# An attention and expert kernel on one core: keys expanded by ScalarE, probabilities divided by GpSimd, heads' output copied out earlier

## Chip, cores and metric

The kernel runs on one core of a Trainium2 chip. The metric is the device time of one execution in microseconds (us); less is better. Engines are TensorE (PE; its weight loads PEld), VectorE (DVE), ScalarE (ACT), GpSimd (POOL), and SyncE (SP), which only issues DMAs.

## What is computed

64 clips of 62 frame pairs, model width 256, all in float32:

```
h = layernorm(tanh(pair @ Wd.T + bd) @ Wp.T + bp)              # "hidden", then "y"
z = norm(h); q = z @ Wq; lat = (z @ Wk + z @ Wv) @ W_down      # latent of 64
k, v = lat @ W_up_k, lat @ W_up_v                              # 16 heads of 16
s = clip(q k / 16) * decay;  h += softmax(s) v @ Wo
z = norm(h); u = sigmoid(z @ Wu + bu)                          # "logit", gate
h += sum over i = 1..ceil(4u) of (u / i) * (relu(z @ W1[e_i] + b1) @ W2[e_i] + b2)
```

## The kernel before

A tile is two clips (128 partitions, 124 rows used), 32 tiles, two to a pair. Each fp32 product is three matmuls (`split_product`, L975 to L977) of a high part, rounded by ScalarE's copy, and a low part, a subtraction on VectorE or, where no PSUM is read, on GpSimd.

The work is a pipeline of 40 steps, written out by hand as one function `step(s)` per engine. Engines run in parallel, but each works through its own list in order; semaphores tie them, and a wait stops everything behind it on that engine. In step s tile n3 = s-3 gets its values v, n4 its scores and softmax, n5 its transposed probabilities, heads' output and output product, n6 the second turn and its gate logit. The four hidden groups of a pair (`hidden`, `hidden_lo`) and the y sums (`front_end`, `y_center`, `y_norm`, `y_scale`) run ahead: four groups and two y tiles a step before step 7, two groups (turned[0], turned[3]) and one y tile from then on, until the x pairs end in step 23 and the y tiles in step 26. Odd steps also split an x pair (`split_x`, ScalarE L572, GpSimd L466) and make latent, keys and queries of a pair; even steps turn the normalised xn of a pair (TensorE L1113). From step 8 units of the experts are mixed in: two a step (ua, ud), from step 29 ("dense") four. After step 39 only experts are left.

The softmax of a tile crosses the engines: scores on TensorE (L1084), clip on VectorE (L865), decay on GpSimd (L520), row maximum and shift on VectorE (L901, L905), exponential on ScalarE (L685), row sum, reciprocal and product with it on VectorE (L912, L918, L920), and one step later eight transposes on TensorE (L1121), copies to pT (L669), the value product (L1147), the copies oT_hi (ScalarE L688) and oT_lo (VectorE L915), and the output product (`ps_at`, L1180).

Keys and queries use one PSUM bank: the key product (L1132), copied by ScalarE to k_cp (L675); then the query product, copied to q_sb (L704). In each step GpSimd expands the keys of one tile (L486): four copies of the keys, each multiplied by a 0/1 mask that keeps one head in four, so that one matmul gives four heads' scores.

The logit (L893, a product and sum in one instruction on VectorE) reads xn2 and wu_b, both in SBUF. `y_bank` gives all y sums before tile 12 PSUM bank 0, so a y sum waits until the one before is centred (L999). `add_output` (L796) adds a finished expert sum from PSUM to the rows; TensorE's next expert sum into that bank waits for it (L1046). VectorE's order in an even step before step 29 is clip, x2_lo, xnT_lo, logit, fh_lo(ua), maximum, shift, add_output, row sum, oT_lo, reciprocal, product, y_center, the output's sum and its statistics, y_scale, xn2, gate weights, fh_lo(ud). In an odd step lat_lo takes the place of xnT_lo, no add_output runs, and statistics and scaling of xn (L944 to L953) stand at the end, about fh_lo(ud). GpSimd's order is x_lo, decay, early y_norm, expansion and hidden_lo, late y_norm, root of h1, root of h0, hidden_lo.

## Time and profile before

| | before |
|---|---|
| time, median of 3 runs | 1240.84 us (1235.59 to 1242.6) |
| the profiled execution's own time | 1237.54 us |
| its span, first to last instruction | 1235.7 us |
| TensorE busy, mean granted clock | 1097.7 us, 0.945 |
| VectorE, ScalarE, GpSimd busy | 736.9, 573.9, 324.1 us |

The clock is given as a share of 2.4 GHz; at any moment it is 2.4 or 1.2 GHz, so 0.90 is a mean of both. In a row of a timeline the number in square brackets is the time for which the engine stood idle before, and what ended it. Times of rows count from the start of the span. Where instructions overlap on an engine, its next one starts some 0.1 us before the end shown.

### The profile page before, as it was taken

The page shows a single profiled execution, that of the slowest core. Times are in us where ns is not written, and L with a number is a line of the kernel's source. Part 1 is how long each engine was busy: PE and PEld are TensorE (multiplying, and loading weights), DVE is VectorE, ACT ScalarE, POOL GpSimd, SP SyncE. Part 2 cuts the span into 40 slices and gives each one's busy share as a digit, 9 for nine tenths or more (in the row PEclk, how much of TensorE's full clock was granted, in tenths as well). Part 3 has the DMA queues.
Part 4 walks back from the last instruction along what each step waited for, and adds up shares of the span by engine and source line. Part 5 has one row for each costly group of instructions (what it writes and reads, how often), then busy time and mean ns, then how long its engine had stood idle before and what let it go on. Part 6 is the DMA issues. An engine that isn't in the chain of part 4 may idle for free.

```text
span 1235.7 us, 21829 instructions
## 1 busy us (share of the span) xinstructions
PE 1097.7 (89%) x8856; PEld 1015.8 (82%) x8856; DVE 736.9 (60%) x1343; ACT 573.9 (46%) x1159; POOL 324.1 (26%) x353
## 2 busy tenths in 40 slices
PE   4777788798889887876899899999999999999997
PEld 4776687787778777775898899999999999999997
DVE  2456577877777787876788843232456465333433
ACT  3453544445444544435455554444444444444443
POOL 3476453544344434325332100100000000000000
PEclk8988888999899888988899999999999999999999
DMA  5101110111011100030210112122111111021311
GB/s 167 63 17 68 34 34 1 34 34 34 1 34 34 34 1 18 17 136 18 85 34 19 33 34 67 34 66 102 66 34 34 66 34 54 23 90 50 93 58 33
DMA packets 29367, 58.47 MB, mean 47 GB/s; under 512 B 3410, under 2 KB 19540, under 8 KB 28244
## 3 DMA queue, kind: packets, MB, share of 16 engines
q1 hardware_dynamic: 29268, 57.09, 14.3%
q8 instruction: 70, 1.15, 0.4%
q14 instruction: 29, 0.24, 0.1%
HBM read 44.89 MB, written 12.19 MB: 46 GB/s over the span
## 4 chain that ended last, share of the span: by engine, by line
PE 65%; DVE 17%; POOL 6%; issue 5%; ACT 5%; DMA 0%; SPq 0%; DVEq 0%; ACTq 0%; POOLq 0%
PE psum L975 21%; PE psum L976 20%; PE psum L977 20%; DVE probs L905 3%; DVE row_max L901 2%; POOL probs L520 2%; DVE xn L893 2%; POOL x_lo L466 2%; DVE row_sum L912 2%; ACT probs L685 2%; DVE xn L953 1%; DVE probs L865 1%; DVE resid L796 1%; PE psum L1147 1%; DVE fh_lo L785 1%
## 5 line engine op out<-in xcount | busy, mean ns | idle before, releaser
L785 DVE TENSOR_TENSOR fh_lo<-psum,fh_hi 128x496 fp32r<-128x496 f32 x256 | 172.2, 673 | 313.1 <-ACT fh_hi L623 313.1
L975 PE MATMUL psum<-we_hi,fh_hi 128*128 128x256 f32 x1024 | 298.3, 291 | 47.0 <-DVE resid L796 43.2
L977 PE MATMUL psum<-we_hi,fh_lo 128*128 128x256 f32 x1024 | 296.5, 290 | 0.0
L976 PE MATMUL psum<-we_lo,fh_hi 128*128 128x256 f32 x1024 | 296.3, 289 | 0.0
L975 PEld LDWEIGHTS psum<-we_hi,fh_hi 128*128 128x128 f32 x1024 | 200.9, 196 | 57.7 <-issue 50.4
L975 PE MATMUL psum<-x_hi,we_hi 128*128 128x248 f32 (+1 forms) x688 | 234.5, 341 | 0.3 <-DVE fh_lo L785 0.3
L976 PE MATMUL psum<-x_lo,we_hi 128*128 128x248 f32 (+1 forms) x688 | 231.5, 336 | 0.0
L977 PE MATMUL psum<-x_hi,we_lo 128*128 128x248 f32 (+1 forms) x688 | 230.6, 335 | 0.0
L619 ACT ACTIVATE psum<-psum,b1T 128x496 f32<-128x496 f32 x168 | 108.9, 648 | 244.5 <-PE psum L977 244.5
L976 PEld LDWEIGHTS psum<-we_lo,fh_hi 128*128 128x128 f32 x1024 | 201.6, 197 | 6.0
L977 PEld LDWEIGHTS psum<-we_hi,fh_lo 128*128 128x128 f32 x1024 | 202.6, 198 | 0.0
L623 ACT ACTIVATE fh_hi<-psum 128x496 fp32r<-128x496 f32 x256 | 150.4, 588 | 8.2
L617 ACT ACTIVATE psum<-psum,b1T 128x248 f32<-128x248 f32 x176 | 70.5, 440 | 175.9 <-PE psum L977 175.8
L977 PEld LDWEIGHTS psum<-x_hi,we_lo 128*128 128x128 f32 x688 | 133.0, 193 | 13.0
L975 PEld LDWEIGHTS psum<-x_hi,we_hi 128*128 128x128 f32 x688 | 134.2, 195 | 6.9 <-DVE fh_lo L785 0.5
L976 PEld LDWEIGHTS psum<-x_lo,we_hi 128*128 128x128 f32 x688 | 133.9, 195 | 6.2
L498 POOL TENSOR_TENSOR we_lo<-we_raw,we_hi 128x512 fp32r<-128x512 f32 x24 | 31.0, 1301 | 308.1 <-ACT we_hi L631 308.1
L975 PE MATMUL psum<-x_hi,wdT_hi 128*128 128x248 f32 x256 | 75.4, 295 | 17.9 <-POOL x_lo L466 11.7
L520 POOL TENSOR_TENSOR probs<-probs,decay 128x992 f32<-128x992 f32 x32 | 76.3, 2384 | 44.0 <-DVE probs L865 43.9
L976 PE MATMUL psum<-x_lo,wdT_hi 128*128 128x248 f32 x256 | 74.2, 290 | 0.0
L977 PE MATMUL psum<-x_hi,wdT_lo 128*128 128x248 f32 x256 | 73.9, 289 | 0.0
L685 ACT ACTIVATE probs<-probs 128x992 f32<-128x992 f32 x32 | 33.1, 1034 | 79.4 <-DVE probs L905 79.4
(138 smaller groups left out, 1938.0 us busy)
## 6 DMA issues: line engine op xcount, KB each, us to landing
x_hi<-x_spill SPq DMA_DIRECT2D x21, 496.0 KB, 3.5
x_lo<-x_spill SPq DMA_DIRECT2D x21, 496.0 KB, 4.4
x_raw<-in_xT_dram SPq DMA_DIRECT2D x16, 496.0 KB, 3.4
we_raw<-in_w_dram SPq DMA_DIRECT2D x6, 1024.0 KB, 7.5
x_spill<-x_hi SPq DMA_DIRECT2D x16, 248.0 KB, 2.5
x_spill<-x_lo SPq DMA_DIRECT2D x16, 248.0 KB, 2.7
out_dram<-resid SPq DMA_DIRECT2D x16, 192.0 KB
resid<-in_w_dram SPq DMA_DIRECT2D x2, 1024.0 KB, 6.7
```

Source lines behind the costliest of these rows:

```text
L466: nc.gpsimd.tensor_tensor(x_lo[:, :, :].rearrange("p k c -> p (k c)"), x_raw[:, :, :].rearrange("p k c -> p (k c)"), x_hi[:, :, :].rearran ...
L498: nc.gpsimd.tensor_tensor(we_lo[e % 2][:, part(i)], we_raw[:, part(i)], we_hi[e % 2][:, part(i)].bitcast(F32), ALU.subtract).then_inc(we_l ...
L520: nc.gpsimd.tensor_tensor(probs[:, n4 % 2, :, 0:S], probs[:, n4 % 2, :, 0:S], decay[:, :].unsqueeze(1).broadcast_to([P, HEADS, S]), ALU.mu ...
L617: last = nc.scalar.activation(ps_f(i)[:, PC * g:PC * (g + 1)], ps_f(i)[:, PC * g:PC * (g + 1)], ACT.Relu, bias=b1T[:, col:col + 1])
L619: last = nc.scalar.activation(ps_f(i), ps_f(i), ACT.Relu, bias=b1T[:, col:col + 1])
L623: nc.scalar.activation(fh_hi[:, i % SLOTS, :, 0:S], ps_f_clips(i), ACT.Copy).then_inc(f_hi_ok, 1)
L685: nc.scalar.activation(probs[:, n4 % 2, :, 0:S], probs[:, n4 % 2, :, 0:S], ACT.Exp).then_inc(exp_ok, 1)
L785: nc.vector.tensor_tensor(fh_lo[:, i % SLOTS, :, 0:S], ps_f_clips(i), fh_hi[:, i % SLOTS, :, 0:S].bitcast(F32), ALU.subtract).then_inc(f_l ...
L905: nc.vector.tensor_tensor(probs[:, n4 % 2, :, 0:S], probs[:, n4 % 2, :, 0:S], row_max[:, :].unsqueeze(2).broadcast_to([P, HEADS, S]), ALU. ...
L975: nc.tensor.matmul(dst, lhs_hi, rhs_hi, start=first, stop=False)
L976: nc.tensor.matmul(dst, lhs_hi, rhs_lo, start=False, stop=False)
L977: return nc.tensor.matmul(dst, lhs_lo, rhs_hi, start=False, stop=last)
```

## The change

The keys' mask moves to ScalarE: four copies from PSUM, each with a mask column as its per-partition scale, write k_exp for both tiles of a pair; k_cp and GpSimd's two expansions go. Query and key product change places on TensorE. The product with the reciprocal row sum moves from VectorE to GpSimd, between its first two hidden_lo, and TensorE's transposes wait for it (`scaled`). On VectorE oT_lo goes ahead of the row sum and the logit goes from the first third of the step to behind y_scale. The y sums of tiles 1, 3, 5 and 7 use PSUM bank 7, so that up to tile 7 only the one before the last need be centred. The regrouping of the value product's loop changes no instruction.

```diff
--- before.py
+++ after.py
@@ -99,7 +99,7 @@
 def y_bank(t):
-    return 0 if t < 2 * (FAST - 1) else 5
+    return 5 if t >= 2 * (FAST - 1) else 7 if t % 2 and t < 8 else 0
@@ -217,8 +217,7 @@
         q_sb = sb("q_sb", [P, KD, 4, HALF], stack=pa)
-        k_cp = sb("k_cp", [P, 2, KD, ROWS], stack=pa)
-        k_exp = sb("k_exp", [P, 2 * KD, HPQ, S], stack=pa)
+        k_exp = sb("k_exp", [P, KD, 4, HPQ, S], stack=pa)
         v_bd = sb("v_bd", [P, 2, HEADS // 2, 2, 2, DH], stack=pa)
@@ -480,14 +480,6 @@
-            def expand_k(n):
-                pool.wait_ge(k_cp_ok, n // 2 + 1)
-                after(pool, sc_sum, n)
-                nc.gpsimd.tensor_tensor(k_exp[:, :, :, :],
-                                        k_cp[:, n % 2, :, :].rearrange("p m (b t) -> p (m b) t", b=2).unsqueeze(2).broadcast_to([P, 2 * KD, HPQ, S]),
-                                        headmask[:, :].unsqueeze(1).unsqueeze(3).broadcast_to([P, 2 * KD, HPQ, S]),
-                                        ALU.mult).then_inc(k_exp_ok, 1)
-
             def split_we0(i):
@@ -499,7 +491,7 @@
             def step(s):
-                n3, n4, n5 = s - 3, s - 4, s - 5
+                n4, n5 = s - 4, s - 5
                 turned = turned_groups(s)
@@ -522,12 +514,12 @@
                         y_norm(t)
-                if s % 2 == 0 and tile_in(n3):
-                    expand_k(n3)
                 if s:
                     hidden_lo(turned[0])
-                if s % 2 and tile_in(n3):
-                    expand_k(n3)
+                if tile_in(n4):
+                    pool.wait_ge(inv_ok, n4 + 1)
+                    nc.gpsimd.tensor_tensor(probs[:, n4 % 2, :, 0:S], probs[:, n4 % 2, :, 0:S],
+                                            row_inv[:, :].unsqueeze(2).broadcast_to([P, HEADS, S]), ALU.mult).then_inc(scaled, 1)
                 hidden_lo(turned[1])
@@ -668,12 +660,10 @@
                     last.then_inc(pT_ok, 1)
-                p = lat_pair(s)
-                if p is not None:
-                    act.wait_ge(k_sum, p + 1)
-                    after(act, k_exp_ok, 2 * p)
-                    nc.scalar.activation(k_cp[:, :, :, :].rearrange("p j m c -> p m j c"),
-                                         ps_qk.rearrange("p m (j c) -> p m j c", j=2), ACT.Copy).then_inc(k_cp_ok, 1)
+                if lat_pair(s) is not None:
+                    act.wait_ge(q_sum, lat_pair(s) + 1)
+                    after(act, sc_sum, min(n4 + 1, TILES))
+                    nc.scalar.activation(q_sb[:, :, :, 0:S], ps_qk.rearrange("p m (b t) -> p m b t", t=S), ACT.Copy).then_inc(q_ok, 1)
                 if s == 0:
@@ -682,9 +672,10 @@
                     act.wait_ge(shift_ok, n4 + 1)
-                    nc.scalar.activation(probs[:, n4 % 2, :, 0:S], probs[:, n4 % 2, :, 0:S], ACT.Exp).then_inc(exp_ok, 1)
+                    nc.scalar.activation(probs[:, n4 % 2, :, 0:S], probs[:, n4 % 2, :, 0:S], ACT.Exp).then_inc(probs_ok, 1)
                 if tile_in(n5):
                     act.wait_ge(pv_sum, n5 + 1)
+                    after(act, at_sum, n5)
                     nc.scalar.activation(oT_hi[:, :, :], ps_oT, ACT.Copy).then_inc(oT_hi_ok, 1)
@@ -700,8 +691,13 @@
                 if lat_pair(s) is not None:
-                    act.wait_ge(q_sum, lat_pair(s) + 1)
-                    nc.scalar.activation(q_sb[:, :, :, 0:S], ps_qk.rearrange("p m (b t) -> p m b t", t=S), ACT.Copy).then_inc(q_ok, 1)
+                    act.wait_ge(k_sum, lat_pair(s) + 1)
+                    if s == 3:
+                        act.wait_ge(ld_small, 16 * 6)
+                    for h in range(HPQ):
+                        last = nc.scalar.activation(k_exp[:, :, :, h, :].rearrange("p m b t -> p (m b) t"),
+                                                    ps_qk.rearrange("p m (b t) -> p (m b) t", t=S), ACT.Copy, scale=headmask[:, h:h + 1])
+                    last.then_inc(k_exp_ok, 1)
                 ffn_hidden(uc)
@@ -881,17 +877,6 @@
                                             xnT_hi[:, :, :].rearrange("p k (b t) -> p k b t", t=S).bitcast(F32), ALU.subtract).then_inc(xnT_lo_ok, 1)
-                if tile_in(n6):
-                    if n6 == 0:
-                        dve.wait_ge(ld_small, 16 * 6)
-                        nc.vector.tensor_scalar(neg_bu[:, :], neg_bu[:, :], -1.0, None, ALU.mult).then_inc(bu_ok, 1)
-                    col = n6 % TPC
-                    if n6 % 2 == 0:
-                        after(dve, g_exp, n6 // 2 - 1)
-                    dve.wait_ge(xn2_ok, n6 + 1)
-                    dve.wait_ge(xn2_turned, n6 + 1)
-                    nc.vector.tensor_tensor_reduce(xn2[:, :], xn2[:, :], wu_b[:, :], 1.0, 0.0, ALU.mult, ALU.add,
-                                                   logit[:, col:col + 1]).then_inc(logit_ok, 1)
                 y_center(y0)
@@ -907,18 +892,15 @@
                     add_output((s - 10) // 2)
-                if tile_in(n4):
-                    dve.wait_ge(exp_ok, n4 + 1)
-                    nc.vector.tensor_reduce(row_sum[:, :], probs[:, n4 % 2, :, 0:S], AX.X, ALU.add).then_inc(sum_ok, 1)
                 if tile_in(n5):
...
                 if tile_in(n4):
+                    dve.wait_ge(probs_ok, n4 + 1)
+                    nc.vector.tensor_reduce(row_sum[:, :], probs[:, n4 % 2, :, 0:S], AX.X, ALU.add).then_inc(sum_ok, 1)
                     dve.wait_ge(sum_ok, n4 + 1)
+                    after(dve, scaled, n4)
                     nc.vector.reciprocal(row_inv[:, :], row_sum[:, :]).then_inc(inv_ok, 1)
-                    dve.wait_ge(inv_ok, n4 + 1)
-                    nc.vector.tensor_tensor(probs[:, n4 % 2, :, 0:S], probs[:, n4 % 2, :, 0:S], row_inv[:, :].unsqueeze(2).broadcast_to([P, HEADS, S]),
-                                            ALU.mult).then_inc(probs_ok, 1)
                 if s >= DENSE:
@@ -930,8 +912,20 @@
                 y_scale(ym)
+                if tile_in(n6):
+                    if n6 == 0:
+                        dve.wait_ge(ld_small, 16 * 6)
+                        nc.vector.tensor_scalar(neg_bu[:, :], neg_bu[:, :], -1.0, None, ALU.mult).then_inc(bu_ok, 1)
+                    col = n6 % TPC
+                    if n6 % 2 == 0:
+                        after(dve, g_exp, n6 // 2 - 1)
+                    dve.wait_ge(xn2_ok, n6 + 1)
+                    dve.wait_ge(xn2_turned, n6 + 1)
+                    nc.vector.tensor_tensor_reduce(xn2[:, :], xn2[:, :], wu_b[:, :], 1.0, 0.0, ALU.mult, ALU.add,
+                                                   logit[:, col:col + 1]).then_inc(logit_ok, 1)
                 if tile_in(n5):
                     dve.wait_ge(h1_rstd_ok, n5 + 1)
+                    after(dve, logit_ok, n5)
                     nc.vector.tensor_scalar(xn2[:, :], tile_rows(n5), h1_mv[:, 0:1], h1_rstd[:, 0:1],
@@ -996,7 +990,7 @@
                 pe.wait_ge(hT_lo_ok, KF * (p + 1))
-                after(pe, y_cent, t)
+                after(pe, y_cent, t - 1 if t < 8 else t)
                 if y_bank(t) == 5:
@@ -1075,7 +1069,7 @@
                     pe.wait_ge(q_ok, n4 // 2 + 1)
-                    pe.wait_ge(k_exp_ok, n4 + 1)
+                    pe.wait_ge(k_exp_ok, n4 // 2 + 1)
                     after(pe, pT_ok, n5)
@@ -1083,7 +1077,7 @@
                                                         q_sb[rows, m, 2 * (n4 % 2) + clip, :],
-                                                        k_exp[rows, 2 * m + clip, :, :].rearrange("p h k -> p (h k)"), start=True, stop=True)
+                                                        k_exp[rows, m, 2 * (n4 % 2) + clip, :, :].rearrange("p h k -> p (h k)"), start=True, stop=True)
                     last.then_inc(sc_sum, 1)
@@ -1105,7 +1099,7 @@
                     pe.wait_ge(xn_ok, 2 * p + 2)
-                    after(pe, q_ok, p)
+                    after(pe, k_exp_ok, p)
                     if p == 0:
@@ -1115,7 +1109,7 @@
                 if tile_in(n5):
-                    pe.wait_ge(probs_ok, n5 + 1)
+                    pe.wait_ge(scaled, n5 + 1)
                     after(pe, clip_ok, min(n4 + 1, TILES))
@@ -1126,12 +1120,12 @@
                     if p == 0:
-                        pe.wait_ge(wup_lo_ok, 2)
+                        pe.wait_ge(wq_lo_ok, 1)
                     for m in range(KD):
-                        for i, t in enumerate((lat_hi, lat_lo)):
-                            last = nc.tensor.matmul(ps_qk[:, m, :].rearrange("p (b t) -> p b t", t=S), wupk2[:, m * P:(m + 1) * P], t[:, :, 0:S],
-                                                    start=(i == 0), stop=(i == 1))
-                    last.then_inc(k_sum, 1)
+                        for k in range(KD):
+                            last = split_product(ps_qk[:, m, :], wq_hi[:, k, m * P:(m + 1) * P], wq_lo[:, k, m * P:(m + 1) * P],
+                                                 xnT_hi[:, k, :], xnT_lo[:, k, :], k == 0, k == KD - 1)
+                    last.then_inc(q_sum, 1)
                 hidden(turned[0], y_before(s + 1) if s == FAST else y_before(s))
@@ -1141,12 +1135,10 @@
                         for clip in range(2):
+                            cols = slice(HALF * clip, HALF * (clip + 1))
                             for j in range(HEADS // 4):
-                                odd, hp = divmod(j, 2)
-                                h = 4 * odd + 2 * m + hp
-                                last = nc.tensor.matmul(ps_oT[32 * j:32 * (j + 1), m, HALF * clip:HALF * (clip + 1)],
-                                                        v_bd[:, n5 % 2, 4 * m + j, clip, :, :].rearrange("p e d -> p (e d)"),
-                                                        pT[:, h, HALF * clip:HALF * (clip + 1)], start=True, stop=True)
+                                last = nc.tensor.matmul(ps_oT[32 * j:32 * (j + 1), m, cols], v_bd[:, n5 % 2, 4 * m + j, clip, :, :].rearrange("p e d -> p (e d)"),
+                                                        pT[:, 4 * (j // 2) + 2 * m + j % 2, cols], start=True, stop=True)
                     last.then_inc(pv_sum, 1)
@@ -1157,19 +1149,19 @@
                     last.then_inc(v_sum, 1)
+                p = lat_pair(s)
+                if p is not None:
+                    pe.wait_ge(q_ok, p + 1)
+                    if p == 0:
+                        pe.wait_ge(wup_lo_ok, 2)
+                    for m in range(KD):
+                        for i, t in enumerate((lat_hi, lat_lo)):
+                            last = nc.tensor.matmul(ps_qk[:, m, :].rearrange("p (b t) -> p b t", t=S), wupk2[:, m * P:(m + 1) * P], t[:, :, 0:S],
+                                                    start=(i == 0), stop=(i == 1))
+                    last.then_inc(k_sum, 1)
                 hidden(turned[1], 0)
...
                     second_layer(ua)
-                p = lat_pair(s)
-                if p is not None:
-                    pe.wait_ge(k_cp_ok, p + 1)
-                    if p == 0:
-                        pe.wait_ge(wq_lo_ok, 1)
-                    for m in range(KD):
-                        for k in range(KD):
-                            last = split_product(ps_qk[:, m, :], wq_hi[:, k, m * P:(m + 1) * P], wq_lo[:, k, m * P:(m + 1) * P],
-                                                 xnT_hi[:, k, :], xnT_lo[:, k, :], k == 0, k == KD - 1)
-                    last.then_inc(q_sum, 1)
                 front_end(ym, turned[0] + 1 if turned[0] is not None else GROUPS)
...
                 if tile_in(n5):
```

## Rows read from the trace of the kernel before

**Rows 1.** Busy time by stretch: us, then each engine's, TensorE's granted clock, DMA
```profile
215.50:500.00 284.50, 241.15 (x2275) 224.58 (x2272) 221.19 (x392) 133.30 (x305) 124.04 (x133) 0.90 0.08 25
...
700.00:1235.70 535.70, 527.32 (x3558) 487.84 (x3557) 232.83 (x446) 245.77 (x418) 22.13 (x20) 1.00 0.17 54
```

**Rows 2.** Waits of TensorE, 215.5 to 500 us: total, times, longest
```profile
PE psum L975 <- DVE resid L796: 26.3, 7, 3.8
PE psum L975 <- DVE oT_lo L915: 13.3, 7, 1.9
```

**Rows 3.** The chain that ended last: start, us, what
```profile
215.51 1.02 ACT x_hi L572
...
338.15 1.02 ACT x_hi L572
...
460.71 1.02 ACT x_hi L572
```

**Rows 4.** VectorE's timeline, odd step; the row at 114.73 is from step 6
```profile
114.73 0.45 DVE L893 CUSTOM_DVE_ANT_0 xn<-xn,wu_b 128x256 f32<-128x256 f32 x1
...
298.69 1.70 DVE L893 CUSTOM_DVE_ANT_0 xn<-xn,wu_b 128x256 f32<-128x256 f32 x1
...
303.85 2.74 DVE L905 TENSOR_TENSOR probs<-probs,row_max 128x992 f32<-128x992 f32 x1
...
309.40 1.19 DVE L920 TENSOR_TENSOR probs<-probs,row_inv 128x992 f32<-128x992 f32 x1
...
316.67 1.14 DVE L953 TENSOR_SCALAR xn<-resid,h_mv,h_rstd 128x256 f32<-128x256 f32 x2
```

**Rows 5.** GpSimd's timeline, the same pair of steps
```profile
300.06 2.53 POOL L520 TENSOR_TENSOR probs<-probs,decay 128x992 f32<-128x992 f32 x1
...
303.69 1.84 POOL L486 TENSOR_TENSOR k_exp<-k_cp,headmask 128x992 f32<-128x992 f32 x1
...
311.23 0.19 POOL L471 TENSOR_TENSOR y_ve<-y_mv,eps 128x1 f32<-128x1 f32 x1 [5.69 <-DVE y_mv L830]
...
323.26 0.66 POOL L480 TENSOR_TENSOR hT_lo<-hT,hT_hi 128x248 fp32r<-128x248 f32 x1
```

**Rows 6.** VectorE's timeline, even step
```profile
319.77 1.83 DVE L893 CUSTOM_DVE_ANT_0 xn<-xn,wu_b 128x256 f32<-128x256 f32 x1
...
323.32 1.65 DVE L905 TENSOR_TENSOR probs<-probs,row_max 128x992 f32<-128x992 f32 x1
324.89 0.86 DVE L796 SCALAR_TENSOR_TENSOR resid<-psum,w_gate,resid 128x256 f32<-128x256 f32 x2
```

**Rows 7.** TensorE's timeline, the same pair of steps
```profile
309.26 0.39 PE L975 MATMUL psum<-wo_hi,oT_hi 128*128 128x256 f32 x1 [1.91 <-DVE oT_lo L915]
...
310.90 0.41 PE L975 MATMUL psum<-we_hi,fh_hi 128*128 128x256 f32 x1
...
325.90 0.55 PE L975 MATMUL psum<-we_hi,fh_hi 128*128 128x256 f32 x1 [3.77 <-DVE resid L796]
```

**Rows 8.** ScalarE: two groups of the page, then two timeline rows
```profile
L619 ACT ACTIVATE psum<-psum,b1T 128x496 f32<-128x496 f32 x168 | 108.9, 648 | 244.5 <-PE psum L977 244.5
...
L623 ACT ACTIVATE fh_hi<-psum 128x496 fp32r<-128x496 f32 x256 | 150.4, 588 | 8.2
...
314.63 0.80 ACT L617 ACTIVATE psum<-psum,b1T 128x248 f32<-128x248 f32 x2 [5.08 <-PE psum L977]
...
633.01 0.80 ACT L617 ACTIVATE psum<-psum,b1T 128x248 f32<-128x248 f32 x2 [0.55 <-PE psum L977]
```

**Rows 9.** Early steps: timelines of TensorE (two rows) and VectorE
```profile
27.41 0.55 PE L1008 MATMUL psum<-bias,ones 128*128 128x256 f32 x1 [1.44 <-DVE resid L838]
...
104.77 0.58 PE L975 MATMUL psum<-wo_hi,oT_hi 128*128 128x256 f32 x1 [4.78 <-DVE oT_lo L915]
...
98.91 2.09 DVE L846 SCALAR_TENSOR_TENSOR resid<-resid,y_rstd,beta_b 128x256 f32<-128x256 f32 x1
```

**Rows 10.** TensorE's timeline, a dense step
```profile
615.65 0.36 PE L975 MATMUL psum<-we_hi,fh_hi 128*128 128x256 f32 x1 [1.29 <-DVE resid L796]
```

5 lines of the change are left out of this document (3 added, 2 removed).

## Prediction

> **What bounds the kernel now.** I read the stages first, then TensorE's waits, then the chain that ended last, then one pair of steps engine by engine. After 700 us TensorE is busy 527 of 536 us, and no line of that part is edited. In the 284.5 us from 215.5 on it is busy only 241 us at a mean granted clock of 0.90 [rows 1]. Its waits there are two: 26.3 us, seven times, for the accumulation on VectorE (L796, named resid), and 13.3 us, seven times, for oT_lo (L915) [rows 2]. Seven pairs of steps lie in that window, so this is 3.8 and 1.9 us a pair. The chain returns to the same place, ScalarE's x_hi, at 215.51 and 460.71 us, six pairs apart [rows 3]: 40.9 us a pair. Two gaps and the 1.2 GHz stretches behind them are what can be won.
>
> **The odd step** (297 to 317 us). The shift L905 starts at 303.85 and takes 2.74 us, in other steps 1.19; GpSimd's expansion of the keys started at 303.69 and took 1.84, so it ended at 305.53, and 305.53 plus 1.1 is 306.6, the end of the shift [rows 4, 5]. VectorE stood still behind GpSimd. The logit L893 does the same: 0.45 us where it slips in between two of GpSimd's instructions, 1.70 and 1.83 us where GpSimd is in the middle of an x_lo or the decay [rows 4, 6]. Then follow the exponential, the row sum and oT_lo, and TensorE starts the output product at 309.26 after 1.91 us idle; 1.6 us later its matmuls take 0.41 us instead of 0.28, the 1.2 GHz level [rows 7].
>
> **The even step** (317 to 338 us). The second gap ends at 325.90, after 3.77 us, and TensorE is at the low level when it resumes [rows 7]. L796 (324.89) stood behind the logit (1.83 us), the row maximum and the shift (1.65, held by a hidden_lo that began at 323.26) on VectorE's own queue [rows 5, 6].
>
> **The change, part by part.**
> *Keys by ScalarE.* Out: one copy of 0.6 us and two GpSimd expansions a pair. In: four copies with a pointer scale, from PSUM. No such row exists; a 128x496 PSUM activation with a pointer bias is 0.648, a plain one 0.588 [rows 8], so 2.4 to 2.6 us, net 2.0 on ScalarE per odd step. Cover: ScalarE idles 5.08 us right behind, before its next ReLU [rows 8]. Where the cover is thin, in a late odd step, 0.55 us [rows 8], that ReLU would come up to 1.5 us late, less the 1.5 us by which the shift frees ScalarE's exponential ahead of it: zero. In step 3 hidden group 2 stands behind them with no cover: +1.2.
> The shift loses its blocker: 2.74 to 1.19, -1.55 in odd steps. A hidden_lo may now start in the same instant; that would give 0.6 back.
> *Query product before key product.* Same matmuls, swapped; hidden and the value product run 0.9 us later in odd steps, inside the 1.9 us gap. Zero.
> *oT_lo ahead of the row sum.* It needs ScalarE's oT_hi, right behind the exponential. With the shift 1.55 and the row sum 1.1 earlier, oT_lo is out at about 306.8 (305.05, the exponential's 1.05, the two copies' 0.7), before TensorE finishes the y sum ahead of it (309.26 less 1.91, so 307.35). The gap of 1.91 goes, and so should the 1.2 GHz stretch behind it. TensorE is then 3.5 us ahead at the end of the step, but this is not won: it next needs xn (L953), which VectorE writes.
> *Division by GpSimd.* Out: 1.19 us on VectorE [rows 4]. In: a 128x992 product with a broadcast operand, as the decay, 2.3 to 2.5 us [rows 5]. Behind it in GpSimd's queue stand hidden_lo, the y normalisation and both layer norm roots. The y root was asked for at 311.23; now VectorE asks at 308.6 and the division holds GpSimd from 307.9 to 310.2: +1.6. TensorE asks for the divided tile a step later, free.
> *Logit moved behind the y scale.* There GpSimd runs only roots of 0.2 to 0.7 us, so it costs 0.45, +0.4 in the odd step.
> So xn in the odd step moves by: shift -1.55, division off VectorE -1.1, y root behind the division +1.6, logit +0.4, GpSimd's 0.7 us idle between the y root and the h root gone -0.7, and fh_lo no longer in front of xn, since TensorE is early, -0.6: **-1.95**. It ended at 317.8 [rows 4].
> Even step: the logit leaves the path, but fh_lo behind it was ready only 0.2 us before the logit ended, so -0.2; the shift 1.65 to 1.19, -0.45: -0.65. Together -2.6 a pair. Against it: TensorE now idles some 2.3 us in front of xn instead of 0.5. Both gaps of before were followed by the 1.2 GHz level [rows 7]. If this one is too, the turn and the first layer (16 matmuls, 0.1 us more each) cost +1.6: -1.0 a pair. The bounds are -2.6 and -1.0; since the gap is near the 1.91 us one, after which the low level came only 1.6 us into the work, I take the middle, **-1.8**.
> Page rule beside it: the Trainium skill, "TensorE: Matmul & The Clock Gate", section "HAM oscillation — how this bites in real kernels", has a waiting TensorE fall to half rate and start the next burst cold; by it alone the pair would give the 1.0, not the 1.8, and the sum below would be 6.4 us smaller.
> *y sums in two banks, steps 1 to 4.* TensorE waited 1.44 us for the centring [rows 9], and 1.35 in each later one of these steps. -2.8 in steps 1 and 2. In steps 3 and 4 the saving is given back: the key copies (+1.2), and the division of 2.4 us in front of three hidden_lo: -0.5 for both.
>
> **The sum.** Steps 1 to 4: -3.3. Steps 5 to 8: the y scale held 2.09 us by an expansion falls to 0.48, and the 4.78 us gap before the output product shrinks with it [rows 9]: -1.5 a step, -6. Steps 9 to 24, eight pairs: -14.4. Steps 25 to 28, whose we_lo splits stay: -0.7 each, -2.8. Dense steps 29 to 35: the one gap of a pair is 1.29 us, again in front of L796 [rows 10]; with the product on VectorE gone (-1.1) and the logit moved it goes in three even steps: -4. Sum -30.5: the profiled execution's 1237.5 becomes 1207. The median of the runs is 3.3 above that execution, so the forecast is **1210 us**. (A measurement of this kernel can tell about 0.5%, 6 us, from no change.)
>
> **Rivals.**
> *A. Forecast*, 1196 to 1224: -17 to -45; 0.60.
> *B. The clock takes the gain.* Low level in every even step (-1.0 a pair, -8), half of the early gain (-5), dense steps unchanged, -2 elsewhere: 1226. For it: both gaps of before had a low stretch. Against: the new gap follows the longest unbroken work. 0.19.
> *C. The division hides nothing* and the kernel gets slower. Place: GpSimd's queue. Point of decision: whether xn of the odd step still ends by 317.8. If hidden_lo lands in the shift (+0.6), and h root and logit take turns behind the division (+1.3), the odd step wins nothing; with the low clock the even step costs +1.0: +8 over eight pairs; in steps 4 to 6 three hidden_lo stand behind the division, 2.4 each, +7: 1256. Against: y root demand lies only 0.7 us behind the division's start. 0.10.
> The Trainium skill, "Perfetto Trace Analysis", section "Optimizing Scalar/DVE Operations", warns that shifting work between VectorE and GpSimd may not help, for they share an SBUF read port. That is case C's direction.
> *D. The gaps move, not the length*: the even step's unbroken run of TensorE from 325.90 and the x_hi behind it at 338.15 [rows 3, 7] set the pair, and the earlier start is lost before them; or ScalarE's copies cost 1 us each and meet the ReLU. 1238 to 1242; 0.11.
>
> **How the numbers follow.** Forecast 1210. The range 1195 to 1236 holds nearly all of A and B and leaves out C and D (0.21). Faster by over 0.5%: A and nearly all of B, 0.79. Within 0.5%: D, 0.11. Slower: C, 0.10.
>
> **What would show it.** Right: L905 at 1.2 us in odd steps; TensorE's wait for oT_lo gone in odd steps; its wait for xn grown to 2 to 3 us; its wait for L796 3.3 us or less; GpSimd's division 2.3 to 2.5 us; key copies 0.60 to 0.65 us; pair period 38.3 to 39.9. Wrong: xn ending no earlier behind the decay, a row sum or y scale waiting for GpSimd, or low clock in both halves.

## The result, and the profile after

The changed kernel takes 1190.75 us (median; 1188.52 to 1191.09) and the kernel before 1240.87 beside it: ratio 0.960, 95% interval 0.957 to 0.963. That is 50 us where 31 were forecast, and outside the range. The profiled execution took 1188.52 us, its span 1186.7.

The page's first part of the changed kernel (busy time, share of the span, instructions):

```profile
PE 1073.5 (90%) x8856; PEld 995.9 (84%) x8856; DVE 644.5 (54%) x1311; ACT 602.8 (51%) x1207; POOL 334.6 (28%) x353
```

The number of matmuls has not changed, yet TensorE is busy 24.2 us less (1097.7 before), and its mean granted clock went from 0.945 to 0.966. Its idle time fell by 24.8 us (138.0 to 113.2). So of the 49.0 us by which the span is shorter, half is fewer us at the low clock level and half is less waiting. This adds up TensorE's time; it does not say which of the two set the length of the kernel.

By stage, as the lead of the changed kernel when ScalarE starts x_hi, or VectorE the clip, of a step: steps 1 to 4 -3.3 us (forecast -3.3); steps 5 to 8 -4.1 (-6); steps 9 to 24 -29.5 (-14.4); from there to step 30 -7.3; dense steps 30 to 35 -3.7 (steps 25 to 35 together -11.0, where -2.8 and -4 were forecast); the rest -1.1.

**Six pairs of steps**, from one x_hi to the sixth after it, as [rows 3] does for before. Busy time by stretch, columns as in [rows 1], first the changed kernel, then the one before:

```profile
204.93:427.72 222.79, 194.13 (x1972) 181.03 (x1968) 148.25 (x331) 127.29 (x284) 114.58 (x114) 0.96 0.09 29
```
```profile
215.51:460.71 245.20, 208.06 (x1972) 193.41 (x1968) 191.23 (x342) 115.98 (x266) 106.32 (x114) 0.90 0.08 26
```

The same 1972 matmuls: a pair takes 37.1 us instead of 40.9, -3.7. In TensorE's time (208.06 - 194.13) / 6 = 2.3 us of this is busy time, and 1.4 is idle time.

What set the length of a pair is seen by cutting it at three events of the timelines: ScalarE's x_hi, the end of VectorE's xn (L953; L947 in the changed kernel), and the start of TensorE's expert sum behind L796 (L792). Means of the same six pairs, us:

| | before | changed |
|---|---|---|
| x_hi to the end of xn | 21.08 | 18.45 |
| end of xn to the expert sum | 8.10 | 7.50 |
| expert sum to the next x_hi | 11.69 | 11.18 |
| pair | 40.87 | 37.13 |

The first leg gave 2.63 us, the second 0.60, the third 0.51. Only in the third did a low stretch that went or became shorter act directly.

TensorE's waits (total, times, longest) in the changed kernel, 200 to 460 us, and its wait for xn in the kernel before, 215.5 to 500 us:

```profile
PE psum L969 <- DVE resid L792: 22.2, 7, 3.2
PE psum L1107 <- DVE xn L947: 11.3, 7, 1.6
```
```profile
PE psum L1113 <- DVE xn L953: 3.7, 7, 0.5
```

Against [rows 2]: the wait for oT_lo is gone, that for the accumulation fell from 3.8 to 3.2 us, and the one for xn grew from 0.5 to 1.6. TensorE's timeline, one pair of the changed kernel:

```profile
296.65 0.66 PE L1107 MATMUL psum<-ident_sb,xn 128*128 128x128 f32 x4 [1.61 <-DVE xn L947]
297.06 0.36 PE L969 MATMUL psum<-x_hi,we_hi 128*128 128x248 f32 x1
297.26 0.27 PE L970 MATMUL psum<-x_lo,we_hi 128*128 128x248 f32 x1
...
304.09 0.53 PE L969 MATMUL psum<-we_hi,fh_hi 128*128 128x256 f32 x1 [3.17 <-DVE resid L792]
304.42 0.42 PE L970 MATMUL psum<-we_lo,fh_hi 128*128 128x256 f32 x1
...
307.98 0.28 PE L1150 MATMUL psum<-wupv,lat_lo 128*128 128x256 f32 x1
```

Behind the new gap of 1.61 us the matmuls take 0.27 us from the second on: the 2.4 GHz level, no low stretch. Behind the gap of 3.17 us they take 0.42 until 307.98, 3.9 us. In the kernel before, the low stretch behind the corresponding gap [rows 7] ran from 325.90 to 331.29, 5.4 us, and the one in the odd step (after the oT_lo gap, 0.41 from 310.68 to 314.08) another 3.4. At that level a matmul is issued every 0.21 us instead of 0.12.

This pair of the kernel before is one of the two slowest in clock. Over the six pairs its timeline has twelve low stretches of 3.4 to 5.4 us, some 44 us in all, 7.4 a pair; the changed kernel has five of 3.4 to 3.9 us, some 18 in all, 3.1 a pair. By an estimate from the two issue intervals (0.213 and 0.118 us), 4.3 us times 0.095 / 0.213 is 1.9 us, most of the 2.3 us of busy time. One pair of the changed kernel has no low stretch, although its gap is as long:

```profile
230.87 0.36 PE L969 MATMUL psum<-we_hi,fh_hi 128*128 128x256 f32 x1 [3.17 <-DVE resid L792]
231.06 0.28 PE L970 MATMUL psum<-we_lo,fh_hi 128*128 128x256 f32 x1
```

There the leg from the expert sum to the next x_hi takes 9.96 us; with a low stretch it takes 11.34 to 11.46, and up to 12.25 in the kernel before.

VectorE and GpSimd in the odd step of the changed kernel, timelines:

```profile
285.10 1.19 DVE L890 TENSOR_TENSOR probs<-probs,row_max 128x992 f32<-128x992 f32 x1
287.66 0.42 DVE L897 TENSOR_TENSOR oT_lo<-psum,oT_hi 128x256 fp32r<-128x256 f32 x1 [1.37 <-ACT oT_hi L679]
...
289.21 0.25 DVE L903 RECIPROCAL row_inv<-row_sum 128x16 f32<-128x16 f32 x1
...
292.62 0.42 DVE L924 CUSTOM_DVE_ANT_0 xn<-xn,wu_b 128x256 f32<-128x256 f32 x1
...
295.53 1.06 DVE L947 TENSOR_SCALAR xn<-resid,h_mv,h_rstd 128x256 f32<-128x256 f32 x2 [0.53 <-POOL h_rstd L537]
```
```profile
285.36 1.45 POOL L480 TENSOR_TENSOR hT_lo<-hT,hT_hi 128x248 fp32r<-128x248 f32 x1 [1.52 <-ACT hT_hi L597]
289.55 1.86 POOL L521 TENSOR_TENSOR probs<-probs,row_inv 128x992 f32<-128x992 f32 x1 [2.73 <-DVE row_inv L903]
291.37 0.19 POOL L471 TENSOR_TENSOR y_ve<-y_mv,eps 128x1 f32<-128x1 f32 x1
```

The shift takes 1.19 us (2.74 in [rows 4]); now it is GpSimd's hidden_lo, begun 0.26 us later, that is held (1.45 against 0.66 in [rows 5]). The division takes 1.86 us, not 2.4, and y_ve stands right behind it. xn ends at 296.59, 18.5 us after the x_hi at 278.13; before it was 21.1 (317.81 less 296.70). The forecast had 1.95 of these 2.65 us.

In the kernel before, TensorE also held up xn: the fh_lo in front of it waited 1.02 us for fh_hi, which ScalarE makes of TensorE's first layer, and so it was in each odd step from 194 to 440 us (0.97 to 1.02). VectorE's row:

```profile
316.08 0.68 DVE L785 TENSOR_TENSOR fh_lo<-psum,fh_hi 128x496 fp32r<-128x496 f32 x1 [1.02 <-ACT fh_hi L623]
```

In the changed kernel this fh_lo (294.36) waits for nothing; xn waits 0.53 us for the h root.

ScalarE's key copies in the changed kernel, timeline (2.37 us for four; a single record is 0.68 on the mean, and the next begins before it ends; 1.30 us idle before the next ReLU):

```profile
288.66 2.37 ACT L698 ACTIVATE k_exp<-psum,headmask 128x496 f32<-128x496 f32 x4
...
292.33 0.80 ACT L609 ACTIVATE psum<-psum,b1T 128x248 f32<-128x248 f32 x2 [1.30 <-PE psum L971]
```

Against [rows 9]: of TensorE's six waits for the centring in front of y sums, 6.6 us together, one of 0.3 us is left, and the gap of 4.78 us in front of the output product is one of 2.15. Between steps 25 and 30 the oT_lo gap of 3.38 us at 550.46 of the kernel before is one of 1.18 at 511.23.

### The profile page after: what moved, and what is told of

Same layout as the page of the kernel before. It is cut to its first block, busy times and chain, and to the rows that moved or that the text cites. A ratio compares the mean times of both kernels' runs of the same rounds, so it can differ in the third digit from the quotient of the medians.

```text
span 1186.7 us, 21907 instructions
## 1 busy us (share of the span) xinstructions
PE 1073.5 (90%) x8856; PEld 995.9 (84%) x8856; DVE 644.5 (54%) x1311; ACT 602.8 (51%) x1207; POOL 334.6 (28%) x353
## 4 chain that ended last, share of the span: by engine, by line
PE 70%; DVE 11%; POOL 9%; issue 6%; ACT 3%; DMA 0%; SPq 0%; DVEq 0%; ACTq 0%; POOLq 0%
PE psum L969 22%; PE psum L970 21%; PE psum L971 21%; POOL probs L521 3%; DVE row_sum L900 2%; DVE row_max L886 2%; PE psum L1140 1%; DVE fh_lo L781 1%; PE psum L1078 1%; POOL h_rstd L530 1%; DVE probs L890 1%; DVE xn L947 1%; PE psum L1115 1%; PE psum L1107 1%; ACT fh_hi L615 1%
## 5 line engine op out<-in xcount | busy, mean ns | idle before, releaser
L969 PE MATMUL psum<-we_hi,fh_hi 128*128 128x256 f32 x1024 | 294.2, 287 | 37.5 <-DVE resid L792 34.5
L971 PE MATMUL psum<-we_hi,fh_lo 128*128 128x256 f32 x1024 | 292.1, 285 | 0.0
L970 PE MATMUL psum<-we_lo,fh_hi 128*128 128x256 f32 x1024 | 291.9, 285 | 0.0
L969 PEld LDWEIGHTS psum<-we_hi,fh_hi 128*128 128x128 f32 x1024 | 197.0, 192 | 48.9 <-issue 38.7
L970 PEld LDWEIGHTS psum<-we_lo,fh_hi 128*128 128x128 f32 x1024 | 197.2, 193 | 6.0
L971 PEld LDWEIGHTS psum<-we_hi,fh_lo 128*128 128x128 f32 x1024 | 198.0, 193 | 0.0
L969 PEld LDWEIGHTS psum<-x_hi,we_hi 128*128 128x128 f32 x688 | 131.6, 191 | 7.2 <-DVE fh_lo L781 0.8
L521 POOL TENSOR_TENSOR probs<-probs,row_inv 128x992 f32<-128x992 f32 x32 | 59.4, 1856 | 167.5 <-DVE row_inv L903 167.5
L480 POOL TENSOR_TENSOR hT_lo<-hT,hT_hi 128x248 fp32r<-128x248 f32 x64 | 57.9, 905 | 74.5 <-ACT hT_hi L597 74.4
```

Of the source, the lines that this page charges most:

```text
L480: nc.gpsimd.tensor_tensor(hT_lo[:, p % 2, g, :, 0:S], hT[:, gi % 2, :].rearrange("p (b t) -> p b t", t=S), hT_hi[:, p % 2, g, :, 0:S].bitc ...
L521: nc.gpsimd.tensor_tensor(probs[:, n4 % 2, :, 0:S], probs[:, n4 % 2, :, 0:S], row_inv[:, :].unsqueeze(2).broadcast_to([P, HEADS, S]), ALU. ...
L969: nc.tensor.matmul(dst, lhs_hi, rhs_hi, start=first, stop=False)
L970: nc.tensor.matmul(dst, lhs_hi, rhs_lo, start=False, stop=False)
L971: return nc.tensor.matmul(dst, lhs_lo, rhs_hi, start=False, stop=last)
```

## The experiments

Each median stands beside that of the kernel before from the same chip (1237 to 1241 us); the ratio has its 95% interval. A gain over the kernel before is given by this ratio. For a difference from the change two figures are given where they differ, by the ratios and by the medians, since the chips' medians of the kernel before differ by up to 3.6 us.

### One part undone at a time

**Keys back on GpSimd** (`u_keys`), with k_cp, both expansions and key product first, as before:

```diff
-                    for h in range(HPQ):
...
+                if s % 2 == 0 and tile_in(s - 3):
+                    expand_k(s - 3)
                 if s:
                     hidden_lo(turned[0])
+                if s % 2 and tile_in(s - 3):
+                    expand_k(s - 3)
```

> The changed kernel with the keys expanded by GpSimd again (k_cp, key product first, two expansions a pair). Chain theory (the time is the serial chain x_hi, decay, shift, exponential, xn, turn, expert sum, and an edit counts by what it does to this chain): the expansion again holds VectorE's port, the odd shift goes from 1.2 back to about 2.7 us and the even one to 1.65, 2.0 us a pair over 16 pairs, and the early y scales are held again: 1190.8 plus 25 to 35, so 1216 to 1226. Load theory (each us taken off VectorE counts and ScalarE's extra 2 us a pair cost the same): 1190 or less. Clock theory (most of the gain is the 1.2 GHz stretch that followed the oT_lo gap): that gap stays closed without the expansion's removal, so under 8 us lost: 1192 to 1199.

Measured 1194.47 us (1191.3 to 1199.8), ratio 0.967 (0.963 to 0.971): 4 to 8 us worse, where the chain theory had 25 to 35. Timelines of VectorE and GpSimd:

```profile
286.44 1.19 DVE L900 TENSOR_TENSOR probs<-probs,row_max 128x992 f32<-128x992 f32 x1
```
```profile
286.46 2.88 POOL L487 TENSOR_TENSOR k_exp<-k_cp,headmask 128x992 f32<-128x992 f32 x1
```

The shift begins 0.02 us ahead of the expansion, and it is the expansion that is held: 2.88 us instead of 1.84. In [rows 4, 5] the expansion began 0.16 us ahead of the shift. In these rows the one that begins first holds the other. The Trainium skill, "SBUF — State Buffer", section "Who interferes with whom", says that VectorE and GpSimd get in each other's way only at the ports that they share, that these are an exclusive lock, and that the order of issue decides who waits; the two rows agree.

**Logit early again** (`u_logit`):

```diff
+                if tile_in(n6):
...
+                    nc.vector.tensor_tensor_reduce(xn2[:, :], xn2[:, :], wu_b[:, :], 1.0, 0.0, ALU.mult, ALU.add,
+                                                   logit[:, col:col + 1]).then_inc(logit_ok, 1)
                 y_center(y0)
```

> The changed kernel with the logit back in the first third of the step, in front of fh_lo(ua). Chain theory: in odd steps it hides in the wait for fh_hi, in even steps it is held by the decay until that ends, 0.35 us past the moment at which fh_lo is ready; dense steps up to 1 us each: plus 4 to 9, 1195 to 1200. Load theory (the logit's held 1.4 us count in each step): plus 30 to 40.

Measured 1196.62, ratio 0.967 (0.964 to 0.970): 6 to 8 us, as the chain theory had it.

**Product back on VectorE** (`u_div`):

```diff
-                    after(dve, scaled, n4)
                     nc.vector.reciprocal(row_inv[:, :], row_sum[:, :]).then_inc(inv_ok, 1)
+                    dve.wait_ge(inv_ok, n4 + 1)
+                    nc.vector.tensor_tensor(probs[:, n4 % 2, :, 0:S], probs[:, n4 % 2, :, 0:S], row_inv[:, :].unsqueeze(2).broadcast_to([P, HEADS, S]),
+                                            ALU.mult).then_inc(scaled, 1)
```

> The changed kernel with the product with the reciprocal on VectorE again, behind the reciprocal. Chain theory: 1.1 us on VectorE against 1.86 us on GpSimd that held the y root by 0.7; about plus 0.4 in each odd step, plus 1.1 in each dense even step, nothing in steps 4 to 6 or a gain there because three hidden_lo are no longer behind the division: 1191 to 1199. Load theory: 32 times 1.1: 1220 or more.

Measured 1214.02 (1208.5 to 1216.1), ratio 0.980 (0.976 to 0.984): +23 to 25 us, three times the upper end of the expectation. In seven pairs, steps 9 to 23, the time rose from 260.2 to 272.8 us and TensorE's busy time from 226.7 to 238.1, its clock 0.92 instead of 0.96. From x_hi to the end of xn a pair takes 19.28 us instead of 18.45, so 0.83 us a pair is a longer chain; dense steps 30 to 35 took 89.5 instead of 85.9. `u_div_fill` below goes on from here.

**oT_lo behind the row sum again** (`u_ot`):

```diff
+                if tile_in(n4):
+                    dve.wait_ge(probs_ok, n4 + 1)
+                    nc.vector.tensor_reduce(row_sum[:, :], probs[:, n4 % 2, :, 0:S], AX.X, ALU.add).then_inc(sum_ok, 1)
                 if tile_in(n5):
                     dve.wait_ge(oT_hi_ok, n5 + 1)
```

> The changed kernel with oT_lo behind the row sum again. Chain theory: oT_lo comes 1.1 us later, TensorE waits about 0.5 us in odd steps, but it has 1.6 us to spare before xn, so the pair stays at 37.4 us; only steps 5 to 8 lose: 1190 to 1196. Clock theory (closing the oT_lo gap and its 1.2 GHz stretch is what gained): the gap comes back, plus 1.5 to 2 us a pair: 1205 to 1220.

Measured 1183.08 (1181.4 to 1186.2), ratio 0.956 (0.953 to 0.959): 5 to 8 us faster than the change, outside both expectations. TensorE's waits, 200 to 460 us:

```profile
PE psum L970 <- DVE resid L792: 22.2, 7, 3.2
PE psum L1108 <- DVE xn L948: 6.0, 7, 0.9
PE psum L970 <- DVE oT_lo L900: 1.3, 7, 0.2
```

The row sum, the reciprocal and with them xn come earlier; xn ends 18.16 us after x_hi instead of 18.45, in every pair; TensorE's wait for it falls from 1.6 to 0.9 us, and oT_lo costs only 0.2. This part of the change was a loss, though a small one: the 95% intervals of the two ratios overlap.

### One part alone, on the kernel before

**Keys on ScalarE alone** (`x_keys`), with k_cp gone and the two products changed over, as in the change:

```diff
-                if s % 2 and tile_in(n3):
-                    expand_k(n3)
...
+                    for h in range(HPQ):
```

> The kernel before with one part of the change: keys expanded by ScalarE, query product first. Race theory (expansion and shift reach the shared port within 0.2 us of each other, and the order is decided by when the decay ends): without the expansion the odd shift is 1.2 instead of 2.74, and the oT_lo gap of 1.91 falls under 0.5 with its 1.2 GHz stretch: 1.5 to 2.5 us a pair, 1237.5 less 20 to 32: 1205 to 1218. Additive theory (what undoing it in the changed kernel cost, 4 to 8 us, is what it is worth): 1230 to 1234.

Measured 1214.32, ratio 0.980 (0.978 to 0.983): -24 us.

**Logit moved, alone** (`x_logit`):

```diff
                 y_scale(ym)
+                if tile_in(n6):
...
+                    nc.vector.tensor_tensor_reduce(xn2[:, :], xn2[:, :], wu_b[:, :], 1.0, 0.0, ALU.mult, ALU.add,
```

> The kernel before with one part of the change: the logit behind the y scale. Race theory: the decay of odd steps is no longer held 0.18 us by the logit, so the shift starts just ahead of GpSimd's expansion, takes 1.2 us and holds the expansion instead (2.9 us): nearly the whole gain of the keys part without touching the keys, 1207 to 1222, and in its trace the odd L905 at 1.2. Additive theory: undoing it cost 6 to 8 us, so 1230.

Measured 1210.04, ratio 0.976 (0.973 to 0.980): -29 us. The expansion stayed on GpSimd. GpSimd's groups (busy us, mean ns, idle before):

```profile
L520 POOL TENSOR_TENSOR probs<-probs,decay 128x992 f32<-128x992 f32 x32 | 74.6, 2330 | 48.5 <-DVE probs L865 48.4
L486 POOL TENSOR_TENSOR k_exp<-k_cp,headmask 128x992 f32<-128x992 f32 x32 | 66.4, 2074 | 6.4 <-ACT k_cp L675 6.4
```

The odd shifts take 1.19 us, but for one of 2.90, and the expansion's mean of 2.07 us says that now it is held. Why moving the logit frees the shift is in [rows 4, 5]: the early logit and the decay overlap, and the decay took 2.53 us instead of 2.35. That 0.18 us decides: without it (2.35 in `x_logit`) the maximum and the shift begin 0.01 to 0.02 us ahead of the expansion. So close a race can fall either way: the one shift of 2.90 us began 0.01 us ahead by the trace and was held all the same.

**Division on GpSimd alone** (`x_div`), the expansions staying there:

```diff
                 hidden_lo(turned[0])
...
+                    pool.wait_ge(inv_ok, n4 + 1)
...
                 hidden_lo(turned[1])
```

> The kernel before with one part of the change: the product with the reciprocal on GpSimd, in the changed kernel's place. The odd shift stays at 2.7 and the oT_lo gap with it. Undoing it cost 25 us, 1.7 us a pair, of which 0.8 us an odd step lies between row sum and xn and the rest is clock: here I expect 10 to 20 us less, 1217 to 1227. If the part only counts through the clock, and the clock is set by the oT_lo gap that stays: 1234 to 1238.

Measured 1232.06 (ten runs), ratio 0.995 (0.993 to 0.996): -7 us, between the two expectations. The odd shift stays at 2.72 us and seven pairs take 286.6 us as before (285.8). VectorE's row in front of xn:

```profile
317.45 0.68 DVE L790 TENSOR_TENSOR fh_lo<-psum,fh_hi 128x496 fp32r<-128x496 f32 x1 [1.74 <-ACT fh_hi L628]
```

This says why the pairs gain nothing. What VectorE sheds, it waits longer for TensorE's first layer: 1.74 us instead of 1.02, and xn ends 21.08 us after x_hi as before. In these pairs a division off VectorE pays only once the oT_lo gap is gone and TensorE is early.

**Keys and logit together** (`x_keys_logit`):

> The kernel before, with the keys on ScalarE and the logit behind the y scale. Alone, the keys gave 26.5 us and the logit 30.8. Theory 1 (each takes away the same hold-up of the odd shift, so that they replace one another): 1203 to 1211 us, hardly better than the logit alone. Theory 2 (they add up, since the logit also leaves the even path): 1184 to 1192. The rest up to the change's 1190.75 would be left to oT_lo and the division by theory 1, and nothing to them by theory 2.

Measured 1205.11 (1202.7 to 1206.8), ratio 0.971 (0.969 to 0.974). Theory 1: the two replace one another; 24 and 29 us make 35, not 53. The other 15 us up to the change came with the division and the y banks, against which oT_lo's new place took some back. 8 of them are there by step 9, where this kernel is 0.9 us behind the kernel before and the change 7.1 us ahead. The edit is that of `x_keys` and that of `x_logit`.

### The division's price and its place

**The division reads the decay table** (`div_decay`) in place of the reciprocals, so that the probabilities are not normalised; nothing else differs:

```diff
-                                            row_inv[:, :].unsqueeze(2).broadcast_to([P, HEADS, S]), ALU.mult).then_inc(scaled, 1)
+                                            decay[:, :].unsqueeze(1).broadcast_to([P, HEADS, S]), ALU.mult).then_inc(scaled, 1)
```

> The changed kernel whose division multiplies by the decay tile again instead of the reciprocals (the probabilities are not normalised): the same size, but the second operand is a row of 62 repeated over heads instead of one value repeated 62 times. If the operand's form sets GpSimd's time, the division takes 2.3 us instead of 1.86 as the decay does, the y root comes 0.5 later in odd steps, 0.5 us a pair and up to 0.5 in steps 4 to 8: plus 5 to 10, 1196 to 1201. If the time is set by what runs beside it, the division stays at 1.86 and the time at 1191.

Measured 1205.22, ratio 0.973 (0.970 to 0.976): 14 to 16 us for 0.48 us an instruction; xn of the odd step ends 0.48 us later. The two groups, first this kernel's, then the change's:

```profile
L521 POOL TENSOR_TENSOR probs<-probs,decay 128x992 f32<-128x992 f32 x32 | 74.9, 2340 | 170.5 <-DVE row_inv L903 170.5
```
```profile
L521 POOL TENSOR_TENSOR probs<-probs,row_inv 128x992 f32<-128x992 f32 x32 | 59.4, 1856 | 167.5 <-DVE row_inv L903 167.5
```

A second operand that repeats one value 62 times makes it cheaper than one read through. With a division of the length that the forecast had, the change would have taken about 1205, inside the stated range, and that would have been luck: the steps on the clock would have been as wrong.

**Division behind the roots** (`late`) of y and h in GpSimd's queue:

```diff
-                if tile_in(n4):
-                    pool.wait_ge(inv_ok, n4 + 1)
...
+                if tile_in(n4):
+                    pool.wait_ge(inv_ok, n4 + 1)
...
                 hidden_lo(turned[3])
```

> The changed kernel with the division behind the y root and both layer norm roots in GpSimd's queue (in front of the last hidden_lo). Chain theory: the y root comes 1.4 us earlier, xn of odd steps is then bound by VectorE and the h roots, 0.6 to 0.8 us earlier: 5 to 12 us less, 1179 to 1186, if the division does not then hold xn on the shared port; if it does (division and xn scaling start together), plus 0 to 1 us a pair: 1190 to 1200.

Measured 1241.07 (ten runs), ratio 1.002 (1.000 to 1.003): the whole gain gone. Timelines of GpSimd, odd step, and of VectorE:

```profile
312.31 1.85 POOL L536 TENSOR_TENSOR probs<-probs,row_inv 128x992 f32<-128x992 f32 x1
```
```profile
312.38 2.59 DVE L947 TENSOR_SCALAR xn<-resid,h_mv,h_rstd 128x256 f32<-128x256 f32 x2
...
330.20 1.94 DVE L929 TENSOR_SCALAR xn<-resid,h_mv,h_rstd 128x256 f32<-128x256 f32 x1 [0.44 <-POOL h_rstd L526]
...
333.72 2.12 DVE L816 TENSOR_TENSOR w_gate<-w_step,u 128x8 f32<-128x8 f32 x1
335.77 0.66 DVE L781 TENSOR_TENSOR fh_lo<-psum,fh_hi 128x496 fp32r<-128x496 f32 x1
```

The division now meets VectorE's work from SBUF to SBUF. xn takes 2.59 us instead of 1.06, xn2 1.94 instead of 0.41, and w_gate, with 8 elements, 2.12 instead of 0.17, since an x_lo is under way. TensorE waits 31.2 us in the run for an fh_lo that stands behind them, and xn ends 24.2 us after x_hi instead of 18.45, on the mean of six pairs. In the change the division lies beside the y centring, the output's sum and its statistics, and they take what they took before (0.48, 0.41 and 0.43 us). Each of them reads PSUM or has a single operand of this size. My term for it (1.6 us on the y root) was the smaller danger; its place was worth 50.

**oT_lo back, and the division late** (`ot_late`), the edits of `u_ot` and `late`:

> Row sum ahead of oT_lo again (which was 4.6 us faster than the changed kernel: 0.3 us a pair) and the division behind the roots. If the two gains are of different places they add: 1172 to 1182; if both only shorten the way from exponential to xn and another wait takes over (fh_lo behind TensorE's first layer): 1180 to 1184.

Measured 1248.33, ratio 1.008 (1.006 to 1.009). The gain of `u_ot` does not carry over.

### The clock by itself

**Useless matmuls in the gap** (`fill`): 20 in TensorE's queue ahead of the expert sum, in even steps 10 to 28; their result is never read.

```diff
+                if s % 2 == 0 and 10 <= s < DENSE:
+                    for i in range(20):
+                        nc.tensor.matmul(psum[:, 7, D:2 * D], wo_hi[:, 0, 0:P], wo_hi[:, 0, :], start=True, stop=True)
                 second_layer(None if ua is None else ua - 1)
```

> The changed kernel with 20 matmuls of no use (128x256, into a free part of a PSUM bank, some 2.4 us) on TensorE in front of the expert sum in even steps 10 to 28, inside the gap of 3.2 us in front of L792. Clock theory of the remaining gap: TensorE is then busy through most of the gap and the 1.2 GHz stretch behind it (about 3 us a pair, 1.5 us lost) goes: 1190.8 less 8 to 16, 1175 to 1183, granted clock 0.98 or more between 170 and 430 us. If the tail behind the gap is not on the chain or the clock does not depend on the gap: 1188 to 1193; if the extra matmuls come in the way: above 1195.

Measured 1183.03, ratio 0.955 (0.954 to 0.957): 6 to 8 us less, with 200 matmuls more. The even step's low stretch is gone in every pair. But in two of the six a new one stands behind the wait for xn, though this wait is as long there as in the four where none came:

```profile
295.05 1.00 PE L1107 MATMUL psum<-ident_sb,xn 128*128 128x128 f32 x4 [1.61 <-DVE xn L947]
...
296.05 0.41 PE L970 MATMUL psum<-x_lo,we_hi 128*128 128x248 f32 x1
```

There the expert sum starts 8.9 to 9.0 us after xn instead of 7.5. This 1.5 us is what the forecast priced at 1.6.

**24 of them in the kernel before** (`x_fill`):

```diff
+                    for i in range(24):
```

> The kernel before, with 24 useless matmuls in TensorE's queue ahead of the expert sum in even steps 10 to 28, and nothing else. They fit into the gap of 3.8 us in front of L796 (24 by 0.12 is 2.8 us), so that no dependency becomes shorter: what is won is clock alone. Theory 1 (the low stretch behind that gap, 5.3 us in which some 24 matmuls take 0.21 us each instead of 0.12, is on the path): 2 us in each of ten even steps, 1217 to 1225 us, mean clock of 215 to 500 us up from 0.90 to 0.95 or more. Theory 2 (the chain through VectorE sets the pair, and TensorE's slower matmuls are hidden in its waits): 1236 to 1243, with the wait for oT_lo longer by what the clock gave.

Measured 1218.09 (1215.8 to 1223.3), ratio 0.983 (0.980 to 0.986): theory 1. TensorE's timeline, and VectorE's of the step before:

```profile
319.42 0.35 PE L975 MATMUL psum<-we_hi,fh_hi 128*128 128x256 f32 x1 [0.92 <-DVE resid L796]
319.61 0.28 PE L976 MATMUL psum<-we_lo,fh_hi 128*128 128x256 f32 x1
...
341.92 0.39 PE L975 MATMUL psum<-wo_hi,oT_hi 128*128 128x256 f32 x1 [1.89 <-DVE oT_lo L915]
```
```profile
297.94 2.73 DVE L905 TENSOR_TENSOR probs<-probs,row_max 128x992 f32<-128x992 f32 x1
```

The shift is held as before, the oT_lo gap is as long as before (1.9), and TensorE resumes with the expert sum 8.1 us after xn's end (311.29), as it did before (325.90 after 317.81). The matmuls behind it run at 0.28 instead of 0.41 us, and the leg from the expert sum to the next x_hi takes 9.95 us instead of 11.69. Besides, in four of six pairs no low stretch follows the oT_lo gap, fh_lo waits for nothing, and xn ends 0.57 us earlier. So the clock alone gives 21 us, or 2.1 a pair (38.8 from x_hi to x_hi). This is what the low level cost the kernel before. It is not what the change took of it, for the change keeps the even step's low stretch in five of six pairs.

**The 20 on `u_div`** (`u_div_fill`), the edits of both:

> The change with the product back on VectorE (1214.0 us alone) and the 20 useless matmuls ahead of the expert sum in even steps 10 to 28 (alone 1183.0, 7.7 under the change). Theory 1 (the product on VectorE costs its 23 us chiefly as clock: in seven pairs TensorE's busy time grew by 11.4 of 12.6 us, at 0.92 instead of 0.96): the matmuls give back far more here than on the change, 15 us or more, so 1190 to 1199. Theory 2 (it costs them as a longer chain through VectorE): the same 6 to 9 us as on the change, 1205 to 1208.

Measured 1198.02 (1195.8 to 1198.3), ratio 0.967 (0.964 to 0.970): the matmuls give 16 us here and 6 to 8 on the change. That is theory 1's number. But with the even gaps filled in both, the product on VectorE still costs 14 to 15 us. The three legs, means of six pairs, us:

| | `fill` | `u_div` | `u_div_fill` |
|---|---|---|---|
| x_hi to the end of xn | 18.46 | 19.28 | 19.38 |
| end of xn to the expert sum | 8.00 | 7.73 | 7.51 |
| expert sum to the next x_hi | 9.96 | 11.82 | 9.95 |
| pair | 36.41 | 38.83 | 36.84 |

The first leg is 0.92 us longer in `u_div_fill` than in `fill`, in every pair: a longer chain through VectorE, with no low stretch in it. "Chiefly clock" is not shown; an estimated 7 us of the 23 are chain in the eight pairs up to step 24 alone (0.92 times 8).

**Both improvements** (`ot_fill`), `u_ot` with `fill`:

> Row sum ahead of oT_lo again and the 20 matmuls in the gap. Clock theory: the 8 to 16 us of the filled gap on top of 1186: 1170 to 1178. If the clock is kept by the small gap at oT_lo as well (0.5 us back in odd steps), 1180 to 1186.

Measured 1171.77 (1171.3 to 1175.2), ratio 0.947 (0.945 to 0.948): the fastest version, 16 to 19 us under the change, with a granted clock of 1.00 from 170 to 430 us. The two gains (5 to 8 and 6 to 8 us alone) add up, and a little more: with xn's gap down to 0.86 us, no pair has a low stretch behind it.

## Why the prediction was too small

- **Bound, waits and chain**: right. Two gaps a pair, the shift behind the expansion, the low level behind the gaps; the change removed the odd gap and kept the even one, as drawn.
- **Steps 1 to 4**: -3.3, as forecast, but with luck in it: without the y banks `x_keys` is 4.1 us behind the kernel before at step 4, where the key copies were counted as +1.2, so larger terms cancel in this sum than the forecast named. **Steps 5 to 8**: -4.1 where 6 were counted; not followed up.
- **The clock**: the step that failed, and the largest term of the miss: 1.3 us of the 1.9 a pair by which the forecast (-1.8) fell short of -3.7. "If this one is too ... +1.6" let the low level take back half of that, +0.8 a pair, behind the new gap in front of xn; that gap was 1.61 us, not 2.3, and no low stretch came behind it in any pair. And the low stretch of the even step got no price at all, though [rows 7] show it; it became shorter, and in one pair of six it did not come, -0.51 a pair. The size of the penalty was right (1.5 us where `fill` shows it), its occurrence was not.
- **The odd step's low stretch** was rightly left without a price of its own. It is most of the 2.3 us of TensorE's busy time that went, but TensorE next needs xn, and its wait for xn grew from 0.5 to 1.6 us. It reaches the pair only through fh_hi, and that is the "fh_lo no longer in front of xn, -0.6" of the forecast (0.57 in `x_fill`).
- **The rule weighed beside it** (the Trainium skill, "TensorE: Matmul & The Clock Gate", section "HAM oscillation — how this bites in real kernels"): a TensorE that waits long enough falls to half rate and starts its next burst cold. The trace of the change agrees behind five of six gaps of 3.17 us and does not behind one; behind 1.6 us no burst was cold in the change, and two of six were in `fill`. The length of the gap alone does not tell which.
- **xn in the odd step, -1.95**: -2.63. 0.5 of the missing 0.7 is the division's length; the shift (-1.55) and the logit (0.42) came as forecast.
- **"GpSimd's division, 2.3 to 2.5 us"**: failed too. I took the decay's row, whose second operand is read through. The nearer row was the expansion, 1.84, whose operands are repeated [rows 5]. It took 1.86, and `div_decay` puts 14 to 16 us on the difference.
- **Even step, -0.65**: from the end of xn to the expert sum -0.60. Nearly right. Together: 0.8 and 0.5 us (clock) and 0.7 (xn), less 0.05 here, are the 1.9 us a pair that were missing.
- **"oT_lo ahead of the row sum"**: counted as the way to close the odd gap; `u_ot` closes it without, and is 5 to 8 us faster. The shift had done it.
- **Dense steps, -4**: -3.7. Steps 25 to 29 gave -7.3 where 2.8 were counted for 25 to 28; there too a gap of 3.38 us became 1.18. What of this is the clock was not tested.
- **Additivity**: I summed parts. Keys and logit substitute each other: 35 us together for 24 and 29 alone, and each undone costs 4 to 8. Against this, the division gives 7 alone and 23 to 25 as the last part, since TensorE holds up xn as long as the oT_lo gap stands (`x_div`).
- **The signs named ahead**: the shift, the wait for oT_lo and the wait for L796 (3.2 us) came as said. The wait for xn (1.6 us, not 2 to 3), the division, the key copies (0.68 us each by their records) and the pair (37.1 us, not 38.3 or more) did not.
- **Rival B**, the low level taking the gain, did not occur in the change; `fill` shows in two pairs what it would have cost. **Rival C**'s price (the y root behind the division) did not decide, but its mechanism, the division held up against VectorE, does in `late`: a few places further down the queue and the change is worth nothing. **D** did not occur.

Not settled: how `u_div`'s 23 us split into chain and low level outside the pairs measured here, what decides whether a gap is followed by a low stretch, and what the y banks are worth, which no run undoes by themselves.
